# A fused pooling, linear, LoRA and stencil kernel: another order of loads, splits and pooled blocks in the prologue

## The diff under test

The SP queue loads the LoRA factors before the first mask and the normal-order x, and wo after two more transposed x tiles. ScalarE rounds the first LoRA factors (256 columns of la and 1024 of lb) before it rounds x, and VectorE makes their low parts after the scans and before the spread maxima are read; the counts are made before the scans. On TensorE three of the warming matmuls before the first projection are left out, the second projection comes in two parts, and the first two pooled blocks have all their own products ahead of their carried ones. The second score comes after the fourth pooled block.

```diff
@@ loads
             load_xT(1)
-            load_xn(0, 0)
-            sp.wait_ge(s["ld_ids"], 16)
-            load_mask(0)
             for raw, common_d in ((la_raw, la_common_d), (lb_raw, lb_common_d)):
                 sp.dma_start(raw[0:4 * RC, :], common_d).then_inc(s["ld_common"], 16)
+            sp.wait_ge(s["ld_ids"], 16)
             load_lora(0)
+            load_mask(0)
+            load_xn(0, 0)
             load_xT(2)
             load_xT(3)
             load_wc(0, 0)
             sp.dma_start(wi[:, :, :], wi_d).then_inc(s["ld_wi"], 16)
-            sp.dma_start(wo[:, :, :], wo_d).then_inc(s["ld_wo"], 16)
             load_xT(4)
             load_xT(5)
+            sp.dma_start(wo[:, :, :], wo_d).then_inc(s["ld_wo"], 16)
@@ TensorE
-            def project(k):
+            def project(k, chunks=range(C)):
...
-                for c in range(C):
+                for c in chunks:
...
-                mm.then_inc(s["proj_mm"], 1)
+                if chunks[-1] == C - 1:
+                    mm.then_inc(s["proj_mm"], 1)
...
-            def pool_block(n, j):
+            def pool_own(n, j):
...
-                    if isinstance(n, int) and n in (0, 2):
-                        pe.wait_ge(s["coef_done"], group(n) + 1)
...
+            def pool_carried(n, j):
+
+                if j == 0 and isinstance(n, int) and n in (0, 2):
+                    pe.wait_ge(s["coef_done"], group(n) + 1)
+                cols = slice(j * P, (j + 1) * P)
                 pe.matmul(xb[j % 2][:, 0:ND], coef[group(n)][:, cols], cs[:, :], start=False, stop=True)\
                     .then_inc(s["num_mm"], 1)
+
+            def pool_block(n, j):
+
+                pool_own(n, j)
+                pool_carried(n, j)
...
-            keep_warm(18)
+            keep_warm(15)
...
             carry_sums(0, 0)
-            project(1)
-            pool_block(0, 0)
-            pool_block(0, 1)
-            score(1)
+            project(1, (0,))
             fold(0, FOLDS[0])
+            for j in range(2):
+                pool_own(0, j)
+            for j in range(2):
+                pool_carried(0, j)
+            project(1, (1,))
             pool_block(0, 2)
             pool_block(0, 3)
+            score(1)
             fold(0, FOLDS[1])
@@ ScalarE
             tanh(0)
+            act.wait_ge(s["ld_cf"], 16)
+            act.wait_ge(s["ld_common"], 2 * 16)
+            round_lora(0, 0)
             split_h(0)
-            act.wait_ge(s["ld_cf"], 16)
             exps(0)
...
             round_coef(0)
-            act.wait_ge(s["ld_common"], 2 * 16)
-            round_lora(0, 0)
             tanh(1)
@@ VectorE
             blocked_rows()
+            counts_by_block()
             v.wait_ge(s["zeros_done"], 1)
             scan_before(0)
             scan_behind(0)
             join_maxima(0)
             scores_in(0)
             block_maxima(0)
+            split_lora(0, 0)
             spread_in(0)
             split_p(0)
             split_carry(0)
             split_coef(0)
-            counts_by_block()
-            split_lora(0, 0)
             finish_x1(0, 0)
-            scores_in(1)
             v.wait_ge(s["ld_wi"], 16)
             add_w(0, 0)
             finish_x1(0, 1)
+            scores_in(1)
             add_w(0, 1)
```

## What the kernel has to compute

```python
# layer 0: masked softmax pooling; the mask goes by the sequence's type (l <= j, l >= j or l != j)
scores = einsum('bsa,a->bs', tanh(einsum('bsd,da->bsa', x, W1) + b1), v)
p      = softmax(where(mask, scores[:, None, :], -1e30))
x     += einsum('bjl,bld->bjd', p, x) / cnt
# layer 1: a 256x256 matrix for the sequence's category
x     += einsum('bti,bio->bto', x, W[cat]) + b[cat]
# layer 2: relu between two matrices, each with a common and an expert LoRA term (rank 16 each)
h      = relu(x @ wi.T + 2 * (x @ ca.T) @ cb.T + 2 * (x @ ea[e].T) @ eb[e].T)
x     += h @ wo.T + 2 * (h @ ca2.T) @ cb2.T + 2 * (h @ ea2[e].T) @ eb2[e].T
# layer 3: a five-point Laplacian and a reaction term
x     += zX * lap_x(x) + zY * lap_y(x) + zR * x * (1 - x)
```

## Where the time went without the edit

| | |
|---|---|
| time, median of 3 runs | 296.86 us |
| profiled execution, its own time | 296.04 us |
| profiled execution, its span | 294.2 us |
| TensorE busy | 279.8 us (95%) |
| VectorE busy | 219.7 us (75%) |
| GpSimd busy | 190.3 us (65%) |
| ScalarE busy | 170.9 us (58%) |
| TensorE share of the chain that ended last | 71% |
| VectorE share of it | 13% |

### One profiled run, no edit

The page is one execution under the profiler, slowest core; times in us unless marked ns, Lnnn a source line. Parts: engine busy times, 40 slices in busy tenths (PEclk is TensorE's granted clock), DMA queues, the critical chain, the costliest instruction groups (busy, mean ns, idle before and its releaser), DMA issues.

```text
span 294.2 us, 4999 instructions
## 1 busy us (share of the span) xinstructions
PE 279.8 (95%) x1365; PEld 214.9 (73%) x1365; DVE 219.7 (75%) x357; ACT 170.9 (58%) x300; POOL 190.3 (65%) x159
## 2 busy tenths in 40 slices
PE   8988998997998999999999999999999999999995
PEld 3436576775786887788788878787878877888772
DVE  1759846994669796888778795979597968874565
ACT  2266676552775657755693569457765676455212
POOL 1414295558369945995499738993699459935802
PEclk9999999997999999999999999999999999999999
DMA  7999420150121413061216031412223130012012
GB/s 251 239 414 375 118 46 3 24 136 0 45 64 48 115 74 96 12 163 68 75 38 160 0 137 41 108 52 107 72 70 91 74 107 0 0 75 71 0 71 74
DMA packets 15687, 27.32 MB, mean 93 GB/s; under 512 B 4676, under 2 KB 9284, under 8 KB 15414
## 3 DMA queue, kind: packets, MB, share of 16 engines
q1 hardware_dynamic: 14804, 26.82, 30.6%
q10 hardware_dynamic: 866, 0.29, 0.4%
HBM read 19.23 MB, written 4.19 MB: 80 GB/s over the span
## 4 chain that ended last, share of the span: by engine, by line
PE 71%; DVE 13%; issue 8%; ACT 6%; DVEq 0%; ACTq 0%
PE rb L334 8%; PE rb L336 7%; PE rb L335 7%; PE ob L334 7%; PE ob L335 7%; PE ob L336 7%; PE xb L334 4%; PE xb L335 3%; PE xb L336 3%; DVE la L1009 3%; DVE lb L1009 3%; DVE w_sum L1032 3%; PE tb L491 3%; PE tb L457 2%; PE ob L546 2%
## 5 line engine op out<-in xcount | busy, mean ns | idle before, releaser
L1038 DVE SCALAR_TENSOR_TENSOR hid_lo<-rb,hid_hi 128x512 fp32r<-128x512 f32 x64 | 43.9, 685 | 33.3 <-ACT hid_hi L733 33.2
L1210 POOL TENSOR_TENSOR wo_lo<-w_sum,wo_hi 128x512 fp32r<-128x512 f32 x32 | 41.8, 1326 | 35.6 <-ACT wo_hi L740 35.6
L733 ACT ACTIVATE hid_hi<-rb 128x512 fp32r<-128x512 f32 x64 | 38.0, 594 | 45.0 <-PE rb L336 45.0
L1210 POOL TENSOR_TENSOR wi_lo<-w_sum,wi_hi 128x512 fp32r<-128x512 f32 x32 | 41.2, 1308 | 33.3 <-ACT wi_hi L740 33.3
L334 PE MATMUL ob<-hid_hi,wo_hi 128*128 128x512 f32 x128 | 52.1, 407 | 1.2 <-DVE hid_lo L1038 1.0
L334 PE MATMUL rb<-x_hi,wi_hi 128*128 128x512 f32 x128 | 50.6, 395 | 0.0
L335 PE MATMUL ob<-hid_lo,wo_hi 128*128 128x512 f32 x128 | 50.1, 392 | 0.0
L336 PE MATMUL ob<-hid_hi,wo_lo 128*128 128x512 f32 x128 | 50.0, 391 | 0.0
L336 PE MATMUL rb<-x_hi,wi_lo 128*128 128x512 f32 x128 | 49.9, 390 | 0.0
L335 PE MATMUL rb<-x_lo,wi_hi 128*128 128x512 f32 x128 | 49.9, 390 | 0.0
L334 PEld LDWEIGHTS ob<-hid_hi,wo_hi 128*128 128x128 f32 x128 | 24.1, 188 | 7.3 <-issue 2.6
(11 more groups left out here) (169 smaller groups left out, 570.3 us busy)
## 6 DMA issues: line engine op xcount, KB each, us to landing
scratch<-xT_dram SPq DMA_DIRECT2D x8, 512.0 KB, 8.5
xn<-xn_dram SPq DMA_DIRECT2D x8, 512.0 KB, 5.6
out_dram<-scratch SPq DMA_DIRECT2D x7, 512.0 KB, 2.6
x_next<-x SPq DMA_DIRECT2D x14, 224.0 KB, 2.5
la_raw<-la_expert_dram SPq DMA_DIRECT2D x8, 320.0 KB, 4.2
lb_raw<-lb_expert_dram SPq DMA_DIRECT2D x8, 320.0 KB, 5.0
wc_raw<-wc_dram SPq DMA_DIRECT2D x8, 256.0 KB, 2.6
wi<-wi_dram SPq DMA_DIRECT2D x1, 1024.0 KB, 10.8
```

The source lines that it names most:

```text
L733: act.activation(hid_hi[:, k % 2, :], rb[k % 2][:, :], ACT.Relu).then_inc(s["hid_hi_done"], 1)
L1038: v.scalar_tensor_tensor(out=hid_lo[:, k % 2, :], in0=rb[k % 2][:, :], scalar=0.0, in1=hid_hi[:, k % 2, :].bitcast(F32), op0=ALU.max, op1= ...
L1210: pool.tensor_tensor(wfold(FOLDS[i], "lo"), w_sum[:, i % WS, :], wfold(FOLDS[i], "hi").bitcast(F32), ALU.subtract).then_inc(s["w_lo_done"], 1)
```

## Measured

The edit cost 2.5% of the run time.

The change makes the kernel slower: 304.03 us median of 4 runs (302.11 to 305.48), against 296.64 us for the kernel before in the same comparison, a ratio of 1.025 (95% interval 1.0177 to 1.0323). The profiled execution took 303.06 us, its span is 301.2 us, 7.0 us longer than before. Comparisons leave out executions that lie more than 1.5% above the fastest of the same kernel, while the medians quoted here hold all of them, so a ratio is not always the quotient of two medians.

A forecast was written before the change was run, and what follows sets the result against it. Up to 36 us one dependent chain through TensorE, ScalarE and VectorE was taken to bound the kernel; division 1.9 us earlier, less some given back, left about 1.4 us, carried through to 295.4 us, range 294.4 to 296.9 us.

The forecast's parts named there:

- The step that failed: VectorE before the scan at 11.83 us: it waits 1.07 us for TensorE, so 1.03 us of counts fits almost exactly.
- the way to slower: In-order load queue: next LoRA factors issued near 35 us, landing over 3 us past 41.3 us, gives about 298.0 us; slower 0.10.
- LoRA split beside the scans: VectorE, 16.4 to about 18.15 us: holds the spread back some 0.4 us; ScalarE busy until 18.89 us, nearly nothing reaches the end.
- The gain that was promised: Between coefficients and layer 1: division starts 1.9 us earlier, some is given back, about 1.4 us is left and carries through.
- The part up to the first division: First two pooled blocks end near 22.3 us, and division starts near 22.4 us, 1.9 us earlier.
- the split of x1: ScalarE's part starts near 26.8 us instead of 28.32 us, VectorE's half near 27.7 us instead of 29.11 us.
- the second fold: After the pooled blocks, before x1's split: fold, score and turns end near 26.6 us.

## Afterwards

### Why the prediction was wrong

**The main cause.** The measured slowdown, 304.03 us against 296.64 us (ratio 1.025, interval 1.0177 to 1.0323), comes from the new load order, drawn out by the counts. With the LoRA factors put first on the SP queue, three small loads on ScalarE's queue land later: types (the types of the sequences) and cb (constants), which VectorE needs ahead of the scans, and cf (constants), which the counts need. Types lands 8.4 us after its issue instead of 5.0 us, cb 8.4 instead of 5.3 us, cf 11.5 instead of 6.3 us. The counts stand ahead of the scans now, and the first scan starts at 16.02 us instead of 11.83 us: 4.19 us. Worked out from the rows, about 2.2 us of it is types, which VectorE takes up 3.34 us later (10.61 instead of 7.27 us) where it had 1.07 us to spare before the scan; the other 2.0 us is the counts, 0.91 us of waiting for cf and 1.04 us of work. TensorE, with nothing to do for 4.04 us, falls from 2.4 to 1.2 GHz, and the stretch from logits to coefficients takes 8.44 us instead of 6.03 us: another 2.41 us. With 0.23 us more up to layer 1 this is 6.83 us of the 7.0 us by which the profiled span grew. In the nine traces of kernels with the new load order the scan starts at 13.79 to 18.86 us, in the two with the old order at 11.83 and 12.24 us. The new load order and the early counts alone, put into the kernel before, took 304.74 us, where the whole change took 303.51 us and the kernel before 299.04 us. The load order alone took 298.33 us against 296.48 us in one comparison and 302.51 us against 296.38 us in another; the changed kernel with the loads put back took 299.35 us, and with only the counts put back 298.60 us, where the changed kernel took 304.61 us.

**The step that failed.** The prediction said that the counts fit almost exactly into VectorE's idle time before the scan. That took the landing times of types, cb and cf from the trace of before, and the change moves 1.28 MB of LoRA factors in front of half a megabyte of x on the queue that shares the DMA engines with them. VectorE's row of counts waited 0.91 us for cf, after it had waited 5.21 us for types, where before it waited 1.92 us for types and nothing for cf. In the first 12 us the SP queue moved 2.22 MB in 702 packets, 3.2 KB each, where before it moved 2.68 MB in 1341 packets, 2.0 KB each. The Trainium skill ("DMA: Bandwidth & Descriptors", section on queues, rings and completion order) states that each DMA engine takes turns between the queues that have work, a packet at a time; the later landings agree with a small queue whose turns come more rarely beside longer pieces, but no run here changed the size of the pieces alone, so that is argued and not shown.

**What it named as the way to slower.** It named the in-order load queue, and rightly that the loads are where this could go wrong, but at the wrong end: it feared the second sequence's LoRA factors, needed at 41.3 us by its reckoning, and not the first small loads. Those factors were issued at 41.72 us instead of 33.10 us, and ScalarE took them up without a wait at 49.62 us instead of 42.78 us, 6.84 us later, no more than everything else by then.

**TensorE's clock.** The prediction had no term for it, since the granted clock was 1.00 in every stretch of the prologue before. In the changed kernel it fell during TensorE's gap of 4.04 us before the logits. With the new load order alone in the kernel before, a gap of 1.65 us left the clock at 1.00 and the stretch from logits to coefficients at 6.04 us, and in another execution a gap of 2.65 us was followed by 0.56 and 7.62 us, 1.58 us more in the same kernel. But the length of the gap does not decide it by itself. The changed kernel with the loads put back kept 1.00 through a gap of 2.54 us, and in the execution with the gap of 1.65 us the clock fell later, at about 28.3 us, where no gap since the logits had been over 0.60 us. The Trainium skill ("TensorE: Matmul & The Clock Gate", Part 1) states that the throttled state is the default and that activity releases it; the changed kernel's trace agrees, with 1.2 GHz after the gap and 2.4 GHz again in the stretch from 28.10 us on. The fall at 28.3 us came with TensorE at work, and its cause stays open. How much of the whole slowdown is the clock's stays open: filling the gaps with 24 more warming matmuls gave 302.42 us over executions from 297.32 to 306.48 us, and did not hold the clock in all of them.

**LoRA split beside the scans: right for VectorE, wrong for ScalarE.** The LoRA factors are rounded by ScalarE and then split by VectorE, now between the scans and the reading of the spread maxima. The prediction let VectorE's split cost nearly nothing, and did not ask when ScalarE could round the factors. In the changed kernel VectorE had split them at 22.96 us, before TensorE released the spread maxima (read at 23.59 us). Though issued 2.02 us earlier, lb's expert half landed at 16.1 us instead of about 15.5 us. With the loads put back ScalarE waited 7.18 us for it ahead of rounding x, VectorE's split waited 0.91 and 0.56 us for ScalarE in turn, and the rounding of the exponentials (p_hi) started 2.37 us later than before. From the logits to the coefficients that kernel took 7.99 us instead of 6.03 us, and layer 1 started at 32.31 us instead of 30.50 us: 1.81 us of the 2.0 us by which its span was longer than before. That is why this kernel stayed slower than before.

**The gain that was promised.** The part up to the first division was right. Where the clock held, in the kernel with the loads put back, the first division came 0.60 us after the coefficients instead of 2.59 us, 1.99 us of gain where 1.9 us were forecast. But of that only 0.56 us was left at the split of x1: 6.80 us after the coefficients instead of 7.36 us, where 1.4 us were forecast. The prediction let the second fold (a product of LoRA factors for the weights) run while VectorE was still dividing; in fact it waits for a copy of the second scores that now stands behind the last division. In that kernel the fold started at 28.33 us, right behind the copy, and all eight turns (the matmuls that transpose x) only then, so ScalarE got x1 at 29.74 us, 2.82 us after the second division started, instead of 1.80 us (26.52 to 28.32 us) before. That is 1.02 us of the gain that went missing.

**What stays open.** Why the changed kernel with only the counts put back is hardly slower than before (ratios 1.0023 and 1.0006; medians of all executions 1.27 and 2.22 us over), although its loads are as in the kernel with the load order alone (1.0109 and 1.0195). Its two traces are of executions of 304.47 and 304.97 us, with the scan at 17.75 and 18.14 us; so late loads can hold the scan back that far without the counts, and what differs in its typical executions is not shown. Why the small loads land at such different times is open too: in the nine traces with the new load order VectorE took up types at 10.18 to 13.95 us.

### What to carry to other kernels

A load that is moved forward on one queue can delay what lands beside it on another, as the small loads here (3.1 to 5.2 us): before trusting a slot for early work, list every load that lands in it and what waits for each, not only the one that moves. Work that needs a load of its own must not be put in front of the critical chain in an in-order engine only because that engine was idle there; it ties the chain to the landing. And when a delay opens a gap on TensorE, the stretch after it may run at the lower clock, so a late start of 4.19 us cost 6.6 us with it.

### What was not expected of the hardware

- The last 320 KB LoRA load, issued 2.02 us earlier, did not land earlier: 10.9 us from issue to landing instead of 8.3 us.
- A load of 4 KB took 8.4 us to land beside them, instead of 5.0 us.
- The same two-part f32 matmul of 512 columns took 1.13 us in the kernel before and 2.08 us after a gap of 4.04 us.
- TensorE's granted clock stayed at 1.00 through a gap of 2.54 us in one trace, and fell to 0.50 in another where no gap since the logits had been over 0.60 us.
- VectorE's join of the scans took 2.06 us in one trace, while GpSimd worked on h_lo, and 0.69 us in the kernel before.
- The start of the same scan in the same kernel differed by 1.18 us between two comparisons (13.79 and 14.97 us), and the median by 4.2 us (298.33 and 302.51 us).
